# Two orders inside the step, and the stream's first step ahead of the opening's last one

### What is the reference?

```python
def reference(...):
    x = layernorm(x + causal_attention(x, Qw, Kw, Vw))     # 8 sequences, 512 x 128
    return layernorm(x + L0_ffn_ref(x, ...))

def L0_ffn_ref(x, ...):
    for i in range(6):
        x = attn_layer(shift_tokens(x), Wqkv[i], ...) + x   # 16 heads of 64, window 32
        x = ffn_layer(shift_tokens(x), ...) + x             # 128 -> 2 x 341 -> 128
    return x

def attn_layer(x, Wqkv, qs, ksc, Wo):
    q, k, v = split(x @ Wqkv)
    q, k = rotary(l2norm(q) * qs), rotary(l2norm(k) * ksc)
    # every window of 32 queries sees the 64 keys of its own and the previous window
    attn = softmax(where(mask, -max, 8 * q @ k.T))
    return (attn @ v) @ Wo

def ffn_layer(x, ...):
    a, gate = split(layernorm(x) @ W1 + b1)
    return a * gelu(gate) @ W2 + b2
```

### Which lines change?

On TensorE the turning of the output tile (t-4) is listed ahead of the scores (t-2), instead of behind them. On ScalarE, in steps with gates, four of the first eight exponents are listed ahead of the gates instead of two: two of them between the two first squares, two behind them; one follows the gates as before, and three instead of five come after the later squares. The stream's step 0 is listed, on every engine, between the opening's steps B+1 and B+2; step B+2 only turns and stores the last sequence.

```diff
@@ pipeline
-                for j in range(NT):
+                for j in range(0 if g else 1, NT):
                     step("first" if g == 0 else "loop", j, g, parts(g * 2 + j // 2), None)
@@ first_steps
-        def first_steps(eng, step):
+        def first_steps(eng, step, fill):
...
             for s in range(B, B + 3):
                 step(s, s % 2, False, s == B, s < B + 2, True, True)
+                if s == B + 1:
+                    fill()
@@ gpsimd
-            split_x(0, 0, 0)
...
+            def fill():
+                split_x(0, 0, 0)
+                attention_step("first", 0, 0, parts(0), None)
+
+            first_steps(pool, first_step, fill)
@@ tensor, attention_step
+                if has[4]:
+                    turn_output(t - 4, has[2])
                 if has[2]:
                     score(at[2], t - 2, part, start, range(PAIRS))
-                if has[4]:
-                    turn_output(t - 4, has[2])
@@ tensor
+            first_steps(pe, first_step, lambda: attention_step("first", 0, 0, 0, 0, parts(0)))
             pe.wait_ge(x_ready, 4 * B)
             for i in range(6):
-                for j in range(2):
+                for j in range(0 if i else 1, 2):
@@ scalar, attention_step
                 if has[0]:
-                    square(j, t, part, (0, 1))
+                    square(j, t, part, (0,))
+                if gated and has[2]:
+                    exponents(at[2], t - 2, 0, range(2))
+                if has[0]:
+                    square(j, t, part, (1,))
...
-                    exponents(at[2], t - 2, 0, range(2) if gated else range(PAIRS))
+                    exponents(at[2], t - 2, 0, range(2, 4) if gated else range(PAIRS))
                 if gated:
                     for c in range(FC):
                         gate(f, c)
                 if gated and has[2]:
-                    exponents(at[2], t - 2, 0, range(2, 3))
+                    exponents(at[2], t - 2, 0, range(4, 5))
...
                 if gated and has[2]:
-                    exponents(at[2], t - 2, 0, range(3, PAIRS))
+                    exponents(at[2], t - 2, 0, range(5, PAIRS))
@@ scalar
+            def fill():
+                act.wait_ge(x_ready, 4)
+                attention_step("first", 0, 0, parts(0), None)
+
+            first_steps(act, first_step, fill)
@@ vector
+            first_steps(dve, first_step, lambda: attention_step("first", 0, 0, parts(0), None))
```

More of the change, by code:

```diff
@@ L509, in split_up @@
                 pool.tensor_tensor(w1_lo[:, :], w1_s[:, :], w1_hi[:, :].bitcast(F32), ALU.subtract).then_inc(w1_split, 1)
-            first_steps(pool, first_step)
             def split_x(slot, t, pos):
@@ L671, in first_step @@
                     mm.then_inc(yt0_done, 1)
-            first_steps(pe, first_step)
             def keys(row, c, at):
@@ L988, in first_step @@
                     act.activation(xs_all[HALF:P, bass.ds(b * SKEW + 1, N)], bank[6][HALF:P, :], ACT.Copy).then_inc(x_ready, 2)
-            first_steps(act, first_step)
             def stage(slot, at):
@@ L1057, in attention_step @@
                         .then_inc(ot_evac, 1)
+                early = part == "first" and j == 1
+                gated = not even and fed[1]
                 if has[0]:
-                    square(j, t, part, (0, 1))
+                    square(j, t, part, (0,))
[3 more added lines that the diff above has]
+                    square(j, t, part, (1,))
                 if role == "last" and j == 3:
                     round_weights((g >> 3) + 1, 0)
-                early = part == "first" and j == 1
-                gated = not even and fed[1]
                 if has[2]:
-                    exponents(at[2], t - 2, 0, range(2) if gated else range(PAIRS))
+                    exponents(at[2], t - 2, 0, range(2, 4) if gated else range(PAIRS))
                 if gated:
@@ L1171, in first_step @@
                     dve.tensor_copy(kT0, bank[0][:, :]).then_inc(k0_evac, 1)
-            first_steps(dve, first_step)
             def rotate(j, t, part, cs):
```

### Where does the old version spend its time?

The page is one execution under the profiler, slowest core; times in us unless marked ns, Lnnn a source line. Parts: engine busy times, 40 slices in busy tenths (PEclk is TensorE's granted clock), DMA queues, the critical chain, the costliest instruction groups (busy, mean ns, idle before and its releaser), DMA issues.

```text
span 3313.4 us, 179570 instructions
## 1 busy us (share of the span) xinstructions
PE 3049.0 (92%) x71952; PEld 2482.1 (75%) x71952; DVE 2804.0 (85%) x5988; ACT 2742.1 (83%) x8799; POOL 2252.9 (68%) x2481
## 2 busy tenths in 40 slices
PE   6798999999999999999999999999999999999995
PEld 4477777777777777777777777777777777777774
DVE  4688888888888888888888888888888888888884
ACT  4487888888888888888888888888888888888883
POOL 2376767777776777677776766777767676777771
PEclk9899999999999999999999999999999999999997
DMA  2021111222211222111122111122211122211111
GB/s 89 10 60 51 48 48 48 54 55 68 54 50 48 55 54 69 48 52 51 49 61 69 48 48 51 50 56 56 69 48 48 49 53 59 69 52 48 48 48 36
DMA packets 112922, 175.90 MB, mean 53 GB/s; under 512 B 27280, under 2 KB 33680, under 8 KB 112784
## 3 DMA queue, kind: packets, MB, share of 16 engines
q1 hardware_dynamic: 112784, 174.41, 19.6%
HBM read 21.22 MB, written 2.10 MB: 7 GB/s over the span
## 4 chain that ended last, share of the span: by engine, by line
PE 62%; ACT 25%; issue 8%; POOL 2%; DVE 2%; DMA 0%; ACTq 0%; POOLq 0%; SPq 0%; DVEq 0%
ACT pr L1011 11%; PE ps L696 9%; PE pu L707 8%; PE pt L732 8%; PE pu L709 5%; PE pu L708 5%; PE px L792 5%; PE px L772 5%; PE px L815 4%; ACT L1011 3%; PE ps L689 3%; ACT sq L1001 3%; ACT qT L1021 3%; ACT gl L1029 2%; PE px L732 2%
## 5 line engine op out<-in xcount | busy, mean ns | idle before, releaser
L1011 ACT ACTIVATE pr<-ps,mx 128x64 f32<-128x64 f32 x3072 | 916.8, 346 | 1.3 <-DVE mx L1222 0.2
L590 POOL TENSOR_TENSOR rt<-rt,rn 128x512 f32<-128x512 f32 x768 | 777.3, 1043 | 174.6 <-DVE rn L1216 168.8
L1011 ACT ACTIVATION_READ_ACCUMULATOR pr<-ps,mx 128x1 f32 x3072 | 737.4, 241 | 0.0
L1185 DVE TENSOR_TENSOR rt<-pu,tab 128x512 f32<-128x512 f32 x768 | 526.1, 685 | 163.9 <-ACT sq L1001 163.7
L580 POOL TENSOR_TENSOR rt<-rt,tmp 128x512 f32<-128x512 f32 x384 | 501.5, 1328 | 152.8 <-DVE tmp L1186 152.7
L707 PE MATMUL pu<-w_hi,x_lo 128*128 128x512 f32 x1152 | 520.5, 452 | 14.9 <-POOL x_lo L517 8.8
L1186 DVE TENSOR_TENSOR tmp<-pu,tab 128x512 f32<-128x512 f32 x768 | 523.0, 681 | 0.0
L567 POOL TENSOR_TENSOR rt<-rt,tmp 128x512 f32<-128x512 f32 x384 | 480.4, 1272 | 18.6 <-DVE tmp L1186 13.1
L1001 ACT ACTIVATE sq<-pu 128x512 f32<-128x512 f32 x768 | 446.8, 597 | 42.9 <-PE pu L709 21.6
L1193 DVE TENSOR_REDUCE ss<-sq 128x16 f32<-128x1024 f32 x384 | 465.0, 1211 | 3.0
L709 PE MATMUL pu<-w_hi,x_hi 128*128 128x512 f32 x1152 | 458.0, 398 | 0.0
(11 more groups left out here) (150 smaller groups left out, 7120.8 us busy)
## 6 DMA issues: line engine op xcount, KB each, us to landing
vw<-v SPq DMA_DIRECT2D x768, 64.0 KB, 2.0
vw<-v SPq DMA_DIRECT2D x384, 128.0 KB, 2.3
vwx<-v SPq DMA_DIRECT2D x384, 128.0 KB, 2.4
w_in<-wqkv SPq DMA_DIRECT2D x20, 512.0 KB, 3.9
wo_s<-wo SPq DMA_DIRECT2D x6, 512.0 KB, 3.4
w_s<-w SPq DMA_DIRECT2D x7, 341.0 KB, 4.5
out<-x SPq DMA_DIRECT2D x8, 256.0 KB, 2.3
w_b<-w SPq DMA_DIRECT2D x6, 192.5 KB, 2.3
```

The source lines that it names most:

```text
L590: pool.tensor_tensor(r, r, per_head(rn[:, j % 2, c, :]), ALU.mult).then_inc(norm_done, 1)
L1011: e = act.activation(pr[:, j % 2, c, par, :], ps[:, par, c * SLOTS:(c + 1) * SLOTS], ACT.Exp, bias=mx[:, j % 2, par, c:c + 1], accum_out=r ...
L1185: dve.tensor_tensor(heads8(r), heads8(u), table(k, j), ALU.mult)
```

### How long did it take before?

| | before |
|---|---|
| time, median of 3 runs | 3317.67 us (3314.45 to 3317.87) |
| profiled execution, time | 3315.15 us |
| profiled execution, span | 3313.4 us |
| PE busy | 3049.0 us (92%) |
| ACT busy | 2742.1 us (83%) |
| DVE busy | 2804.0 us (85%) |
| POOL busy | 2252.9 us (68%) |
| chain that ended last, by engine | PE 62%, ACT 25%, issue 8%, POOL 2%, DVE 2% |

### What happened to the run time?

Change in run time: -1.2%.

| | before | after |
|---|---|---|
| time, median | 3317.18 us (3314.45 to 3317.87, 4 runs) | 3276.3 us (3275.62 to 3280.05, 4 runs) |
| ratio to before | | 0.988, 95% interval 0.9867 to 0.9894 |
| span of the profiled execution | 3313.4 us | 3274.3 us |
| PE busy | 3049.0 us | 3046.7 us |
| ACT busy | 2742.1 us | 2731.4 us |

The kernel became 41 us (1.2%) faster, more than twice the 17 us that were forecast. The work is the same (179570 instructions in both), so the time came out of waits and out of the way in which the pieces follow each other.

The account below looks back on a forecast made before the run. Even steps were bound by TensorE, odd steps by TensorE up to the first projection, then ScalarE. From 3317.7 us, 14 us for the exponents and 4 us for the opening gave 3300 us, range 3286 to 3314 us.

Parts of the forecast that it names:

- the same sum in either order: TensorE before the first projection: reordering turn and scores leaves the first square where it is, so this order gains nothing.
- the earlier eviction: ScalarE: output turned first takes 1.57 us of idle time from before its eviction; it becomes idle before the first square.
- The exponents: ScalarE, odd steps: two exponents fill the gap between first squares, 0.19 us, at most 18 us; counted 0.15 us, 14 us.
- The counter-effect: Gates some 0.4 us later delay hidden product, later rotations and values' projection; adverse case 0.2 us per odd step, 3333 us.
- its slack: TensorE, odd steps: the 0.88 us it waits for the last exponent, said to barely cover the later gates.
- The opening: Step 0 starts at 127.81 instead of 132.50, 4.7 us; the emptying step's copies cost about 0.8 us; about 4 us remain.

### Why was the prediction wrong?

**The main cause.** The forecast was 3300 us with a range down to 3286 us; measured were 3276.3 us against 3317.2 us. The gain that was missing from the sum is TensorE's order. With the output's turning put ahead of the scores alone, the kernel took 3294.4 us against 3316.8 us: 22 us less, where the prediction counted none. It is worth that because the output's turning then stands directly behind the turning of the probabilities. In the chain of waits, where a piece runs from the end of the one before to its own end, it takes 0.50 us there, and 0.64 us behind the scores.

**The step that failed** is the sentence that turn, scores and projection have the same sum in either order. It took each group's duration for a constant. In an odd step the four groups ahead of the first projection (the turning of the probabilities, the masks, the scores and the turning of the output) took 3.58 us in the chain of before and 3.45 us in the chain of after, with scores of the same length. On average the first projection came 0.15 us sooner in an odd step with this order alone. As every odd step runs over TensorE up to the first square and over ScalarE from there, all of this reached the end. Some 0.05 us more came in each even step, together 0.2 us in each pair of steps, and there are 96 pairs. With these 22 us in the sum, the forecast would have been 3278 us.

**It was not the earlier eviction.** With the output turned between the masks and the scores, ScalarE's eviction of it came 1.6 us sooner in odd steps, nearly as early as in the changed kernel, and the time was that of before: 3315.4 us, ratio 0.9993 (0.9983 to 1.0003). TensorE's turning took 0.65 us there. The prediction was right that the 1.57 us of ScalarE's idle time before the eviction would move in front of the first square: the waits before it fell from 260.0 to 3.4 us, and those before the squares rose from 21.6 to 255.4 us.

**The exponents** were judged rightly. The gap between ScalarE's first two squares was put at 0.19 us per odd step, of which 0.15 us were counted, 14 us in all, because the gates come later. With two exponents between the squares and the rest as before, the kernel took 3299.3 us, 17.5 us less (14.5 us by the spans of the profiled executions), and the stretch from the first square to the query's eviction was 0.17 us shorter. The counter-effect was there as described: in the changed kernel TensorE waits 24.3 us in all for the later hidden product (4.7 us before), and its wait for the last exponent fell from 88.3 to 38.5 us. A little over half of its slack was used up and covered this.

**The opening** was judged rightly too: 4 us were counted, 4.7 us for the earlier start of the stream's step 0 less 0.8 us for the emptying step's copies behind it. With this part alone the kernel took 3311.8 us, 5.0 us less (ratio 0.9986, 0.9976 to 0.9995). In the changed kernel GpSimd split step 0's input at 127.43 us, as soon as its power for the opening's last sequence was done, instead of at 132.50 us, and step 1's first projection began at 139.19 us instead of 143.51 us. Of the 5.1 us gained at step 0, 4.3 us were left at step 1, so the copies cost some 0.8 us.

**Why a turning is cheaper beside another one** is not settled. By the profile's rows, turnings use the array as 64x128, scores as 64x32, masks and projections as 128x128. In the old order, from the turning of the probabilities to the first projection, the shape changes four times, in the new order three times, and with the output between masks and scores four times again; the times, 3.45, 3.30 and 3.49 us on average, follow this count. The Trainium skill states in "TensorEngine Tiling (Array Packing)", Key Properties, that changing the tiling mode drains TensorE. By that rule each change avoided saves something, and these traces agree with about 0.15 us for one. But in all of them the change avoided is also the one between two turnings.

A further kernel kept the output's turning behind the scores and put the masks ahead of the turning of the probabilities, directly behind the value projection, which has their shape. It took 3244.8 us against 3317.4 us. Most of that has another reason: in odd steps the turning of the probabilities waits 0.39 us on average for VectorE, which still reads the same tile, and the masks now run inside this wait, while in even steps they run while the query's eviction ends. From that turning to the first projection an odd step took 2.83 us instead of 3.45 us. The two mask matmuls are 0.45 us of this. The other 0.17 us would fit one change of shape less, with the turnings apart, but 0.09 us of it lies in scores that were shorter for no reason that was found. So the change of shape is the likelier cause, and it is not shown.

### What carries over to other kernels?

Where TensorE runs many small groups, a group's cost depends on its neighbour: compare the time that one group takes behind different neighbours in the trace before calling an order free. When idle time moves off one instruction, look at what the next one waits for; here most of 260 us only moved, and moving it alone gained nothing, while 0.2 us per pair of steps on the other engine gave 22 us. And where a stage begins with a group that waits for another engine, put work that is ready in front of it. A gap that the profile calls "issue" can be such a wait: look in the kernel for the semaphores of the group behind it, and in the trace for the instruction that raises them.

### What did the runs show that was not expected?

- The same 16 matmuls of the output's turning took 0.50 us behind another turning and 0.64 to 0.65 us behind scores or masks, from the end of the group before to their own end. Counted from start to start, the two turnings took 1.14 us side by side and 1.30 us apart.
- TensorE stood idle for 0.39 us on average (36.8 us in 95 steps) between the value projection and the next turning in odd steps. The profile calls this "issue", but it ended 0.1 us after VectorE's normalisation of the output each time. With the masks there instead, the kernel was 72.6 us faster, more than the whole change gave.
- Three parts of a change, measured alone, gave 44.9 us by the medians and 39.5 us by the profiled executions, against 41 and 39.1 us for the whole.
